# First attention of a two-layer cross-attention kernel: PV runs over six key tiles in two groups, the maxima six groups ahead, their transposes one group sooner

**Trace summary.** How to read it: one execution, slowest core, us unless ns; L and a number is a source line. 1 busy time by engine, 2 the same in 40 slices (tenths; PEclk the granted TensorE clock), 3 DMA queues, 4 the chain that set the end, 5 groups by cost and what they waited for, 6 DMA issues and landing times. The chain is left out here.

```text
span 3391.2 us, 103743 instructions
## 1 busy us (share of the span) xinstructions
PE 3089.1 (91%) x43360; PEld 1885.9 (56%) x43360; DVE 1955.7 (58%) x4928; ACT 1471.3 (43%) x3254; POOL 1402.8 (41%) x1106
## 2 busy tenths in 40 slices
PE   2899999999999999968839999999999999999977
PEld 1466666556665556655614555555555555555556
DVE  4344444444444444433226777777777777777745
ACT  0133333333333333331105666666666666666640
POOL 0555555455555555500034445544445544455400
PEclk7999999999999999979868999999999999999985
DMA  5777767667766666640143443444344443444332
GB/s 136 164 160 160 160 159 160 140 157 159 162 160 157 157 151 150 142 115 29 32 127 107 107 109 108 118 115 116 97 113 112 115 116 100 115 109 115 84 91 76
DMA packets 319947, 420.68 MB, mean 124 GB/s; under 512 B 187276, under 2 KB 222732, under 8 KB 319480
## 3 DMA queue, kind: packets, MB, share of 16 engines
q1 hardware_dynamic: 259984, 396.81, 47.0%
q10 hardware_dynamic: 59496, 17.24, 2.6%
HBM read 159.35 MB, written 25.69 MB: 55 GB/s over the span
## 5 line engine op out<-in xcount | busy, mean ns | idle before, releaser
L1405 DVE CUSTOM_DVE_ANT_0 a_mx<-a_mx,a_mask_f 128x500 f32<-128x500 f32 x1536 | 1001.6, 707 | 361.8 <-PE a_mx L1428 361.8
L1346 ACT ACTIVATE a_probs<-a_ex 128x448 f32<-128x448 f32 x1536 | 725.0, 545 | 455.8 <-PE a_ex L1445 455.8
L984 DVE TENSOR_REDUCE a_neg_max<-a_mx 128x1 f32<-128x1500 f32 x256 | 440.4, 1720 | 606.3 <-PE a_mx L1008 606.3
L1445 PE MATMUL a_ex<-a_stack_q,a_stack_k 112*128 112x224 bf16 (+1 forms) x3072 | 551.3, 260 | 0.0
L1442 PE MATMUL a_ex<-a_i,a_stack_m 120*128 120x448 bf16 x1536 | 547.8, 357 | 3.6 <-ACT a_stack_q L1355 0.5
L932 ACT ACTIVATE a_probs<-a_ex 128x448 f32<-128x448 f32 x768 | 363.4, 548 | 411.5 <-PE a_ex L1020 411.4
L1074 PE MATMUL a_pj<-a_ctxt,a_w_sb 128*128 128x512 f32 (+1 forms) x768 | 374.8, 611 | 63.3 <-DVE a_identb L953 38.2
L1060 PE MATMUL a_pj<-a_w_sb,a_ctxt 128*128 128x256 f32 (+1 forms) x1536 | 388.5, 396 | 15.5 <-issue 6.0
L1467 PE MATMUL a_pv<-a_probs,a_v_sb 128*9 128x112 f32 x12288 | 400.1, 260 | 0.0
L1265 POOL TENSOR_SCALAR a_mask_f<-a_mask_f 128x1500 f32<-128x1500 f32 x32 | 127.5, 3986 | 638.4 <-DMA a_mask_f<-in_amask 590.8
L1445 PEld LDWEIGHTS a_ex<-a_stack_q,a_stack_k 112*128 112x128 bf16 (+1 forms) x3072 | 302.1, 98 | 144.4 <-issue 1.1
(11 more groups left out here) (139 smaller groups left out, 3384.1 us busy)
## 6 DMA issues: line engine op xcount, KB each, us to landing
a_stack_k<-a_k_parts SPq DMA_DIRECT2D x384, 375.0 KB
a_ctxt<-in_ctx_t SPq DMA_DIRECT2D x64, 1500.0 KB, 6.3
a_stack_k<-a_mask_p SPq DMA_DIRECT2D x256, 164.1 KB
a_stack_k<-a_k_parts SPq DMA_DIRECT2D x1536, 23.4 KB
a_mask_f<-in_amask SPq DMA_DIRECT2D x64, 328.1 KB
o_t<-a_ot_sb ACTq DMA_DIRECT2D x192, 56.0 KB, 3.1
l_ot<-o_t SPq DMA_DIRECT2D x4, 1792.0 KB, 9.4
a_kmask<-in_kmask SPq DMA_DIRECT2D x32, 187.5 KB, 6.6
```

The source lines that it names most:

```text
L984: nc.vector.tensor_reduce(neg_max[w % 2][:, pair:pair + 1], mx[:, :, 0:CH], AX.XY, ALU.max, negate=True).then_inc(s_mxd, 1)
L1346: nc.scalar.activation(probs[(3 * ss + j) % NP][:], ex[j][:, 0:COLS], ACT.Exp).then_inc(s_exp, 1)
L1405: nc.vector.tensor_tensor_reduce(out=mx[j][:, 0:CH], in0=mx[j][:, 0:CH], in1=mask_f[x][:, c * CH:(c + 1) * CH], scale=1.0, scalar=-3.40282 ...
L1445: mm = nc.tensor.matmul(bank[:, g * 4 * LQ:(g + 1) * 4 * LQ], stack_k[s][0:ROWS_EXP[g], g, keys], stack_q[s][0:ROWS_EXP[g], 4 * g:4 * g + ...
```

**Old kernel.**

| what | value |
|---|---|
| median of three runs | 3395.8 us (3389.56 to 3399.66) |
| profiled execution | 3393.0 us, span 3391.2 us, mean granted clock 0.953 |
| TensorE (PE) busy over the span | 3089.1 us (91%) |
| VectorE (DVE) busy | 1955.7 us (58%) |
| ScalarE (ACT) busy | 1471.3 us (43%) |
| GpSimd (POOL) busy | 1402.8 us (41%) |
| maxima's reduction, L984 DVE x256 | 440.4 us, mean 1720 ns |
| exponent, L932 ACT x768 | 363.4 us, mean 548 ns |
| maxima's scores, L1008 PE x1536 | 211.5 us, mean 382 ns |
| key parts into the key stack, DMA x384 | 375.0 KB each |

**Computes.**

```python
q = (x @ q_w + q_b).reshape(B, LQ, H, HD).transpose(0, 2, 1, 3)
k = (encoder_hidden_states @ k_w + k_b).reshape(B, LK, H, HD).transpose(0, 2, 1, 3)
v = (encoder_hidden_states @ v_w + v_b).reshape(B, LK, H, HD).transpose(0, 2, 1, 3)
scores = jnp.einsum('bhqd,bhkd->bhqk', q, k) * scale
scores = jnp.where(mask, scores, mask_value)
attn = jax.nn.softmax(scores, axis=-1)
out = jnp.einsum('bhqk,bhkd->bhqd', attn, v)
```

**Modification.**

`use_probs` runs in quarter 2 for slots 0 to 5 and in quarter 0 of the next unit for slots 6 to 11, instead of three slots in every quarter. Nine probability buffers replace six. `LEAD` goes from 5 to 6, so the maxima, their reduction and their split run one quarter earlier, and the transposes and ScalarE's copy of them move from quarter 3 to quarter 2. The exponent scores of slot 9, which use the same bank as the transposes, wait for that copy. The probability buffers are indexed by the running count of tiles.

```diff
-    LEAD = 5
-    NP = 6
+    LEAD = 6
+    NP = 9
...
-                                nc.scalar.activation(probs[(3 * ss + j) % NP][:], ex[j][:, 0:COLS],
+                                nc.scalar.activation(probs[t % NP][:], ex[j][:, 0:COLS],
                                                      ACT.Exp).then_inc(s_exp, 1)
...
-                        if ss == 3 and unit_in(i, v + 1):
+                        if ss == 2 and unit_in(i, v + 1):
                             act.wait_ge(s_mt, UPI * i + v + 2)
...
+                if slot == 9:
+                    wait(pe, s_neg, min(UPI * i + v + 2, NU))
                 if slot == 0:
                     pe.wait_ge(s_neg, UPI * i + v + 1)
...
             def transpose_max(i, w):
                 pe.wait_ge(s_np, UPI * i + w + 1)
-                wait(pe, s_exp, SLOTS * (UPI * i + w) - 2)
+                wait(pe, s_exp, SLOTS * (UPI * i + w) - 5)
...
-                                              probs[slot % NP][0:rows, head * LQ:(head + 1) * LQ],
+                                              probs[(SLOTS * (UPI * i + v) + slot) % NP][0:rows, head * LQ:(head + 1) * LQ],
...
-                        if ss == 3 and unit_in(i, v + 1):
+                        if ss == 2 and unit_in(i, v + 1):
                             transpose_max(i, v + 1)
-                        for j in range(3):
-                            if ss > 0 and unit_in(i, v):
-                                use_probs(i, v, 3 * ss - 3 + j)
+                        for j in range(6):
+                            if ss == 2 and unit_in(i, v):
+                                use_probs(i, v, j)
                             if ss == 0 and unit_in(i, v - 1):
-                                use_probs(i, v - 1, SLOTS - 3 + j)
+                                use_probs(i, v - 1, 6 + j)
```

More of the change, by code:

```diff
@@ L1095, in body @@
                         project(i, v, (ss, 1))
-                        if ss == 3 and unit_in(i, v + 1):
+                        if ss == 2 and unit_in(i, v + 1):
                             transpose_max(i, v + 1)
-                        for j in range(3):
-                            if ss > 0 and unit_in(i, v):
-                                use_probs(i, v, 3 * ss - 3 + j)
+                        for j in range(6):
+                            if ss == 2 and unit_in(i, v):
+                                use_probs(i, v, j)
                             if ss == 0 and unit_in(i, v - 1):
-                                use_probs(i, v - 1, SLOTS - 3 + j)
+                                use_probs(i, v - 1, 6 + j)
             iterations(pe, body)
-            for j in range(3):
-                use_probs(NI - 1, UPI - 1, SLOTS - 3 + j)
+            for j in range(6):
+                use_probs(NI - 1, UPI - 1, 6 + j)
 def attention1(nc, q_stack, ctx_t, amask, wk, bk, wv, ones_d, eye_d, i2_d, ident_d, o_t):
```

**Estimate beforehand.** The prediction took TensorE to bound the first attention. A gross gain of 35 us, less 13 for the split and 5 for the key stack, gave about 17 us less: 3378 us, range 3352 to 3405.

**Effect.** Change in run time: +1.9%.

The changed kernel takes 3460.22 us (3452.1 to 3466.21), the kernel before 3394.43 us in the same comparison: ratio 1.0191, 95% interval 1.0167 to 1.0214. It is 66 us slower. The forecast was 3378 us, in a range of 3352 to 3405.

The account below looks back on a forecast made before the run.

Parts of the forecast that it names:

- TensorE is bound by its work, as the waits listed against it are short: First attention: TensorE was taken to be nearly always busy, with short waits listed against it.
- Each merge of two PV runs saves 0.12 us: First attention's PV: four merges a batch at about 0.12 us each give 0.5 us, 15 us over the stage.
- Two waits go, about 20 us: TensorE's waits on VectorE's reduction and, before the transposes, on exp vanish: 5.2 and 5.0 us in 700 us, about 20 over the stage.
- The split of the maxima delays the key copy, about 13 us: Key-projecting unit: the split ahead of VectorE's reduction delays key copy and projection, up to 0.8 us a batch; about half counted.
- The key stack lands about when it is needed, 5 us in all: Stack DMAs need about 11 us, maxima read them a quarter sooner: slack of 8 us becomes about none, costing 5 us.
- A batch takes about 46 us: First attention: a batch is two units and takes about 46 us, 32 times.
- worst case: Strongest opposite case: stack 1.5 us late every batch and split costing its full 0.8 us, about 3434 us; slower had chance 0.19.

**Why the prediction was wrong.**

The change is 66 us slower, not 17 us faster, and its main cause was not in the forecast at all: TensorE waits for its own instructions. With the PV runs over six key tiles put in alone (lead and transposes as before) the kernel took 3432.1 us against 3394.8, 37 us more, with 58 us of idle time that no semaphore explains in 29 batches, against 22 us before. With the same instructions and 1.3 MB less key-stack traffic a batch it took 3364.2 us and 10.6 us of that idle time were left. The stalls stand a whole number of 256-instruction blocks apart, and in all 165 that are longer than 0.3 us, over the eight kernels measured, the last transfer of the instruction queue begins 2.3 to 3.4 us ahead of the stall's end. PV in two quarters out of four puts 192 of TensorE's recorded loads and matmuls per run into quarters 0 and 2 and none into the others. Two stack loads follow each other in each batch and keep the DMA engines full for over 20 us, and in that stretch a block of 256 instructions takes about 7 us to come (estimated from the medians of 6.6 to 7.9 us that the instructions ahead of a stall and the stall took together). The 256 instructions ahead of a stall took 6.3 us to run before, and 5.0 us with the merged runs alone. A stall of 2 to 4 us costs more than itself, as the granted clock falls behind it: over the 29 batches TensorE ran at half speed for 17.1 us before and for 54.6 us after.

- **TensorE is bound by its work, as the waits listed against it are short.** The waits that were read were right, but waits marked issue stood beside them, two of them larger than the two that the forecast counted on. Of the kernel before, 600 to 1300 us (total us, times, longest):

```profile
PE a_pv L1043 <- issue: 6.4, 5, 4.5
PE a_pj L1060 <- issue: 6.0, 4, 3.2
```

  The sum has no term for them. The change made them longer, from 22.1 to 51.3 us in 29 batches, which is the largest growth of any wait, and the clock lost behind them comes on top. This is the step that failed.
- **Each merge of two PV runs saves 0.12 us.** The run itself does: 1.30 us from the start of the merged run to the next group, against twice 0.71 us. Over a batch less came of it. Undisturbed batches of the kernel with the merged runs alone took 41.6 us against 42.0, but about 0.3 us of this is a wait on the maxima that went, and 0.2 us were lost to a new wait on ScalarE; that leaves about 0.3 us for four merges where 0.5 was forecast.
- **Two waits go, about 20 us.** They went: 9.6 us (maxima) and 9.0 us (transposes) in 29 batches.
- **The split of the maxima delays the key copy, about 13 us.** It cost 12.1 us in 29 batches (17.7 to 29.8), the wait in the quarter behind the split going from 0.3 to 0.7 us. Here VectorE's split runs until its next reduction, which starts at once behind it:

```profile
1032.29 0.82 DVE L972 TENSOR_TENSOR a_neg_rest<-a_neg_max,a_neg_parts 128x4 f32<-128x4 f32 x1
...
1033.57 1.71 DVE L984 TENSOR_REDUCE a_neg_max<-a_mx 128x1 f32<-128x1500 f32 x1
1035.20 0.74 DVE L962 SCALAR_TENSOR_TENSOR a_k<-a_pj,a_bk_sb,a_kmask 128x512 f32<-128x512 f32 x1
```

- **The key stack lands about when it is needed, 5 us in all.** The mechanism was right, the size was not. In the changed kernel the wait is 0.7 to 2.0 us in 18 of 29 batches, 25.0 us together, and the fill of the pipeline was left out: with only the maxima and the transposes a quarter sooner, and PV as before, the kernel took 3416.3 us, 21.5 us more, of which 13.7 us lie ahead of the first full batch, behind two waits of 7.07 and 4.61 us. The sum took the first load as if it had the DMA engines to itself. With the second load held until the first had landed, the wait in 1200 us fell from 23.5 to 10.6 us and the kernel took 3423.3 us instead of 3460.2.
- **What the clock takes back.** No term stood for it. In the changed kernel the time outside waits is 41.02 us a batch, as before the change (41.01), so that the merges show no gain in TensorE's working time. With two of the six transfers of its first key-stack load shortened, and nothing else altered, it is 40.38 us, which is 18.6 us less over 29 batches. The time at half speed fell from 54.6 to 17.1 us in the same comparison, and half of that difference is 18.8 us.
- **A batch takes about 46 us.** That is the stage over 32. Between the first key projections of two batches the kernel before takes 43.1 us on average; the rest is the filling and the draining of the pipeline. No term of the sum hung on it.

With the merged runs alone the kernel lost 37.3 us and with the sooner maxima alone 21.5 us, 58.8 of 65.8 us. The last 7 us are within what the 95% intervals of the three ratios leave open (6 to 8 us each side), so no further cause is shown. The forecast's worst case, 3434 us from the stack and the split alone, lacked the larger of the two causes.

**What to carry to other kernels.**

Read the rows marked issue before moving work on a fully unrolled engine: if stalls stand in the middle of a group, a fixed number of instructions apart, and each ends just behind a transfer of the instruction queue, the engine waits for instructions, and the budget to keep is instructions per microsecond over a whole block, in the stretch where bulk DMA runs. A batch of small matmuls that fits into a shorter time is a gain only if its instructions arrive. Work moved ahead needs its operands ahead as well: add up all loads that are in flight by then, not only the one it reads, and count the first iterations by themselves.

**What the runs showed of the hardware.**

- Instructions share the DMA engines with the data. One 16.4 KB transfer serves 256 loads and matmuls of TensorE; in all 165 stalls longer than 0.3 us TensorE went on 2.3 to 3.4 us after the start of such a transfer. With the key stacks loading, the 128 matmuls ahead of a stall and the stall together took 6.6 to 7.9 us (medians of the five kernels with whole loads); with 1.3 MB less traffic a batch that fell to 5.1 us, and the idle time from 58.0 to 10.6 us. The Trainium skill, "Runtime: NRT & Kernel Launch", section "Instruction fetch mechanics", calls the cost of passing a block boundary "mostly hidden". In the quiet parts of a batch the traces agree: of the 41 stalls longer than 0.3 us in the 29 batches before and after the change none stood where the DMA engines were less than 0.8 busy. Beside the loads they don't, with stalls of up to 4.47 us before and 4.02 us after. Nor do they at the end of the stage, where the DMA engines are nearly idle and 128 small matmuls take only 2.3 to 4.8 us: 16 stalls of 0.32 to 1.30 us stand there in the eight kernels.
- A stall of a few microseconds lowers TensorE's clock for what follows. Stretches of the changed kernel around a stall of 2.60 us; PEclk is the granted clock as a share of full speed:

```profile
1040.00:1046.00 6.00, 6.00 (x163) 3.83 (x160) 4.16 (x3) 3.08 (x7) 5.63 (x8) 1.00 1.04 231
1046.00:1050.00 4.00, 1.40 (x4) 0.63 (x3) 0.61 (x1) 0.00 (x0) 2.85 (x3) 0.75 1.12 239
1050.00:1054.00 4.00, 4.00 (x32) 3.15 (x31) 1.68 (x5) 0.84 (x2) 0.00 (x0) 0.50 1.04 221
1054.00:1058.00 4.00, 4.00 (x22) 2.86 (x20) 0.82 (x1) 1.65 (x4) 0.00 (x0) 0.89 1.06 227
```

  The clock is 1.00 (2.4 GHz) before the stall and 0.50 (1.2 GHz) for the 4 us from 1050 us. The projection in it took 3.78 us against 1.99:

```profile
1048.78 0.58 PE L1008 MATMUL a_mx<-a_stack_k,a_stack_q 97*56 97x500 bf16 x1 [2.60 <-issue]
1049.28 3.78 PE L1062 MATMUL a_pj<-a_w_sb,a_ctxt 128*128 128x256 f32 x8
```

  The Trainium skill, "TensorE: Matmul & The Clock Gate", Part 1, says that the granted share is either the half or the full rate in the kernels measured there. The clock records of these traces agree, as they hold 0.50 and 1.00 alone; 0.75 and 0.89 are stretches that hold both.
- A load that is issued 11 us behind another still delays it: with the second key-stack load held until the first had landed, the wait for the first fell from 23.5 to 10.6 us in 1200 us.
